# A fused block on eight cores: loads in another order, the second pair's u products directly behind the first pair's, the wide B and C products later, and a new order of all stages

### What is the reference?

```python
u = (x @ in_proj_w.T).reshape(B, T, H, P)
sel = x @ sel_proj_w.T
B_proj = sel[..., :H * N].reshape(B, T, H, N)
C_proj = sel[..., H * N:2 * H * N].reshape(B, T, H, N)
scal = sel[..., 2 * H * N:].reshape(B, T, 3, H)
dt = jax.nn.softplus(scal[:, :, 0] + dt_bias)
lam = jax.nn.sigmoid(scal[:, :, 1])
cum_angle = jnp.cumsum(dt * scal[:, :, 2], axis=1)
B_proj = apply_rope_cumangle(B_proj, cum_angle)
C_proj = apply_rope_cumangle(C_proj, cum_angle)
h = alpha * h + beta * Bx_prev + gamma * Bx_t
y_t = jnp.einsum('bhpn,bhn->bhp', h, Cp_t)
```

### Which lines change?

- Loads: the identity (`mask[:, 0:1]`) is issued ahead of the own tile of pair 0. After the wait for pair 0's first tiles come pair 1's tiles and the other masks, and only then, behind a new wait for pair 1, the bc weights. Pair 2 and 3 wait for the masks instead of for the bc weights. Odd pairs load tiles 1 to 4 first and 5 to 7 with the own tile second.
- xT_hi and xT_lo get a ninth place: the own tile of odd pairs is turned last and lies there (`xT_slot`, `xT_group`, `tiles_of`).
- `u 1 k` follows directly on `u 0 k`; `center_bc` and `z 0 k` come later, with new banks and waits (`z_bank`, `u_free`, `z_free`).
- `zeros` is 128 wide instead of 256, and so are the matmuls of `fill`. Of 12 fills 7 stand before the first `turn` and none between the turns.
- The last bias (`biased[2]`) is added by VectorE instead of GpSimd.
- The list of stages has another order throughout; 40 `warm` stages as before, at other places.

```diff
+            sp.dma_start(mask[:, 0:1], by_name[:, 0:1]).then_inc(ld_ident, 16)
             rows(0, 1, ld_x[0])
-            sp.dma_start(mask[:, 0:1], by_name[:, 0:1]).then_inc(ld_ident, 16)
...
             sp.wait_ge(ld_x[0], 32)
+            pair(1)
+            sp.dma_start(mask[:, 1:], by_name[:, 1:]).then_inc(ld_mask, 16)
+            sp.wait_ge(ld_x[3], 32)
             sp.dma_start(w_raw[:, BC:], bc_w).then_inc(ld_bc, 16)
-            sp.dma_start(mask[:, 1:], by_name[:, 1:]).then_inc(ld_mask, 16)
-            sp.wait_ge(ld_bc, 16)
-            pair(1)
+            sp.wait_ge(ld_mask, 16)
             pair(2)
             pair(3)
...
             def residual(p):
-                add_bias(2, p, x3_dve, b_f)
                 root(2, p)
...
             def stats_of(n, g):
-                dve.wait_ge(ld_x[2 * n + g], 32 - 16 * g)
+                for k in range(2) if n % 2 else (g,):
+                    wait_rows(dve, n, k)
...
             def residual(p):
                 add_product(1, p, ob_pe, bank(p)[:, 2 * P:3 * P], x3_dve)
                 variance(2, p)
+                dve.tensor_tensor(xb[:, p], xres[:, p], b_f[:], ALU.add).then_inc(biased[2], 1)
...
             if n == 1 and k == 0:
-                eng.wait_ge(z_act, 4)
+                eng.wait_ge(u_act, TILES - 1)
...
             def fill(_):
-                pe.matmul(bank(1)[:, 0:256], zeros[:, 0:P], zeros[:, 0:256], start=True, stop=True)
+                pe.matmul(bank(1)[:, 0:P], zeros[:], zeros[:], start=True, stop=True)
```

More of the change, by code:

```diff
@@ L55 @@
 STAGES = """
[L56 to L75, removed]
@@ new lines @@
+u 0 3; u 0 4; stats 0 0; stats 0 1; stats 1 0; turn 1 0; u 0 5; stats 1 1; u 0 6; turn 1 1; u 0 7; u 1 0; dt_a 0; u 1 1; dt_b 0; dt_c 0; beta 0;
+u 1 2; u 1 3; alpha 0; u 1 4; stats 2 0; u 1 5; center_bc 0; stats 2 1; sums 0; angles 0; center_bc 1; u 1 6; weights 0; cosines 0; weigh 0 1;
+weigh 0 2; weigh 0 3; u 1 7; z 0 0; z 0 1; center_bc 2; sum 0 1 0; dt_a 1; sum 0 1 1; sum 0 2 0; sum 0 3 0; dt_b 1; dt_c 1; center_bc 3; sum 0 2 1;
+weigh 0 4; z 0 2; rope 0 0; z 0 3; alpha 1; z 1 0; turn 2 0; turn 2 1; z 1 1; z 1 2; z 1 3; sum 0 3 1; u 2 0; u 2 1; u 2 2; turn_own 0 0; sum 0 4 0;
@@ new lines @@
+sums 1; turn_own 0 1; u 2 3; sum 0 5 0; sum 0 6 0; beta 1; band 0; rope 0 1; weigh 0 5; weigh 0 6; weigh 0 7; angles 1; cosines 1; scores 0;
+sum 0 5 1; sum 0 6 1; sum_out 0 0; sum 0 7 0; sum 0 7 1; weights 1; rope 1 0; weigh 1 1; weigh 1 2; z 2 0; z 2 1; values 0; u 2 4; turn 3 0; u 2 5;
+u 2 6; turn 3 1; u 2 7; sum_out 0 1; sum 1 1 0; z 2 2; rope 1 1; weigh 1 3; z 2 3; turn_own 1 0; u 3 0; sum 1 1 1; u 3 1; sum 1 2 0; weigh 1 4;
+dt_a 2; dt_b 2; dt_c 2; sum 1 3 0; beta 2; u 3 2; band 1; sum 1 2 1; sum 1 3 1; sum 1 4 0; alpha 2; sums 2; turn_own 1 1; ffn_sum 0; u 3 3;
@@ new lines @@
+weigh 1 5; weigh 1 6; scores 1; states 0; sum_out 1 0; stats 3 0; stats 3 1; angles 2; cosines 2; z 3 0; sum 1 5 0; carried 0; sum 1 5 1; z 3 1;
+weights 2; rope 2 0; weigh 1 7; weigh 2 1; sum 1 6 0; values 1; turn_y 0; u 3 4; u 3 5; sum 1 6 1; weigh 2 2; u 3 6; u 3 7; dt_a 3; dt_b 3; alpha 3;
+project 0; dt_c 3; beta 3; z 3 2; z 3 3; weigh 2 3; weigh 2 4; sum 1 7 0; sum 1 7 1; sum 2 1 0; sum 2 1 1; rope 2 1; band 2; sum_out 1 1; sum 2 2 0;
+sum 2 2 1; ffn_in 0; weigh 2 5; turn_own 2 0; ffn_weights 0; sums 3; sum 2 3 0; sum 2 3 1; turn_own 2 1; sum 2 4 0; scores 2; angles 3; cosines 3;
@@ new lines @@
+sum 2 5 0; weigh 2 6; states 1; sum 2 5 1; ffn_turn 0; weights 3; weigh 2 7; ffn_center 0; sum_out 2 0; sum_out 2 1; weigh 3 1; sum 2 6 0; sum 2 6 1;
+weigh 3 2; carried 1; sum 2 7 0; sum 2 7 1; sum 3 1 0; sum 3 2 0; rope 3 0; values 2; turn_y 1; weigh 3 3; sum 3 1 1; ffn 0; weigh 3 4; weigh 3 5;
+weigh 3 6; sum 3 2 1; project 1; sum 3 3 0; sum 3 3 1; sum 3 4 0; sum 3 5 1; sum 3 5 0; qkv_turn 0; rope 3 1; turn_own 3 0; qkv 0; sum 3 6 1; band 3;
+turn_own 3 1; ffn_turn 1; sum 3 6 0; scores 3; ffn_in 1; sum_out 3 0; weigh 3 7; ffn 1; states 2; sum 3 7 0; sum 3 7 1; qkv_turn 1; sum_out 3 1;
@@ new lines @@
+carried 2; qkv 1; early 0; states 3; turn_y 2; values 3; carried 3; project 2; ffn_in 2; ffn_turn 2; turn_y 3; ffn 2; warm 0; warm 1; project 3;
+ffn_turn 3; qkv_turn 2; warm 2; warm 3; ffn_in 3; ffn 3; qkv 2; warm 4; qkv_turn 3; early 1; warm 5; qkv 3; warm 6; warm 7; warm 8; warm 9; warm 10;
+warm 11; warm 12; warm 13; warm 14; warm 15; warm 16; warm 17; warm 18; warm 19; warm 20; warm 21; warm 22; warm 23; warm 24; warm 25; warm 26;
+warm 27; early 2; late_keys 0; soft 0; warm 28; warm 29; warm 30; warm 31; warm 32; late_query 0; norm 0; weigh_values 0; soft 1; weigh_values 1;
```

81 lines of the change are left out of this document (50 added, 31 removed).

### What does the profiler show before the change?

The page is one execution under the profiler, slowest core; times in us unless marked ns, Lnnn a source line. Parts: engine busy times, 40 slices in busy tenths (PEclk is TensorE's granted clock), DMA queues, the critical chain, the costliest instruction groups (busy, mean ns, idle before and its releaser), DMA issues. The chain is left out here.

```text
span 198.6 us, 3674 instructions; the slowest of 8 cores (193.9 to 198.6 us)
## 1 busy us (share of the span) xinstructions
PE 187.9 (95%) x1322; PEld 142.0 (71%) x1322; DVE 157.8 (79%) x377; ACT 92.6 (47%) x199; POOL 38.1 (19%) x72
## 2 busy tenths in 40 slices
PE   7999787999999999999999999999999978899995
PEld 6677476777677867598676458564698966799884
DVE  0616789978999989988999979899985454759982
ACT  2259558647686676357545366323423521111120
POOL 1312261000000000004020008544041155000063
PEclk9999995899999999999999999999999985559999
...
DMA packets 9731, 6.89 MB, mean 35 GB/s; under 512 B 6224, under 2 KB 8688, under 8 KB 9584
## 3 DMA queue, kind: packets, MB, share of 16 engines
...
...
## 5 line engine op out<-in xcount | busy, mean ns | idle before, releaser
L1143 PE MATMUL ps<-wu,x_all 128*128 128x512 f32 x96 | 46.8, 605 | 0.0
L352 DVE TENSOR_TENSOR wu<-u_buf,packed 128x1024 f32<-128x1024 f32 x28 | 33.9, 1234 | 0.7 <-PE ps L1143 0.7
L1029 PE MATMUL ps<-w_hi,xT_hi 128*128 128x268 f32 (+1 forms) x80 | 31.9, 399 | 1.2 <-DVE xT_lo L729 1.1
L511 ACT ACTIVATE u_buf<-ps 128x536 f32<-128x536 f32 (+1 forms) x33 | 20.0, 614 | 16.7 <-PE ps L1031 14.8
L1031 PE MATMUL ps<-w_hi,xT_lo 128*128 128x268 f32 (+1 forms) x80 | 25.4, 318 | 0.0
L1030 PE MATMUL ps<-w_lo,xT_hi 128*128 128x268 f32 (+1 forms) x80 | 25.3, 316 | 0.0
L1143 PEld LDWEIGHTS ps<-wu,x_all 128*128 128x128 f32 x96 | 16.6, 193 | 11.8 <-issue 11.1
L511 ACT ACTIVATE z_raw<-ps 128x512 f32<-128x512 f32 (+2 forms) x34 | 14.7, 459 | 19.4 <-PE ps L1236 12.5
L1029 PEld LDWEIGHTS ps<-w_hi,xT_hi 128*128 128x128 f32 x80 | 15.7, 197 | 7.1 <-issue 5.9
L1030 PEld LDWEIGHTS ps<-w_lo,xT_hi 128*128 128x128 f32 x80 | 15.7, 196 | 3.6 <-issue 3.1
L459 POOL TENSOR_SCALAR rstd<-mv 128x4 f32<-128x4 f32 x8 | 1.6, 202 | 79.1 <-DVE mv L722 78.8
...
## 6 DMA issues: line engine op xcount, KB each, us to landing
...
w_raw<-bc_w SPq DMA_DIRECT2D x1, 1024.0 KB, 8.9
...
w_raw<-us_w ACTq DMA_DIRECT2D x1, 268.0 KB, 5.7
...
```

The costliest lines, as they stand in the source:

```text
L352: return eng.tensor_tensor(wu[:, k % 3].rearrange("p (a c h e) -> p a c h e", a=2, c=2, e=PD), u, by, ALU.mult)
L511: return act.activation(dst, src, ACT.Copy)
L1029: pe.matmul(dst, hi, w_hi[:, w], start=True, stop=False)
L1143: last = pe.matmul(bank(4 - 2 * c + part), x_all[:, tile_of(q, i), :], wu[:, slot, 512 * part:512 * part + 512], start=i == 1, stop=i == PRE)
```

### How fast was the old version?

| | us |
|---|---|
| median of 3 runs | 198.73 (198.53 to 198.84) |
| the profiled execution, its own time | 200.42 |
| its span, slowest core (5) | 198.6 |
| spans of the 8 cores | 193.9 to 198.6 |
| TensorE (PE) busy, core 5 | 187.9 (95%) |
| VectorE (DVE) busy, core 5 | 157.8 (79%) |
| ScalarE (ACT) busy, core 5 | 92.6 (47%) |
| GpSimd (POOL) busy, core 5 | 38.1 (19%) |

### What happened to the run time?

The edit saved 3.1% of the run time.

The changed kernel takes 192.68 us (median of 4 runs, 192.15 to 193.04), against 198.76 for the kernel before beside it (198.53 to 198.84). The ratio is 0.9685, 95% interval 0.9653 to 0.9716: 6.1 us faster, where 3.2 were forecast. Now and then a run is disturbed on a whole die (217.8 us in one run of the changed kernel, 224.0 in one of the kernel before); the ratios leave such runs out. The profiled execution took 193.04 us, its span is 191.3.

The account below looks back on a forecast made before the run. It took TensorE's clock on the last core as part of the bound, with TensorE and VectorE nearly bounding the middle. Main part -3.6 and tail +0.4 gave -3.2 from 198.73: 195.5 us, own forecast 194.0 to 197.0, range 191.5 to 198.2.

Parts of the forecast that it names:

- the prediction's own sign: Listed signs of a wrong prediction, among them the slowest core's low stretch in the tail gone or much longer.
- rival (a): Late low-clock stretch in the tail vanishes on the slowest cores: 190.0 us; chance of all better than forecast 0.2.
- The start, -0.5: Start to first u product: between 2.05 us earlier and 0.6 later, taken as 11.0 us, 0.5 earlier.
- the early bound: First u product at 9.45 us, 2.05 us earlier, with TensorE at the full clock.
- the late bound: First u product at 12.1 us, 0.6 us later, with TensorE at the low clock until then.
- First weighting 2.25 us earlier behind the first u: Chain from first u product to first weighting 2.25 us shorter; first weighting at 29.85 us against 32.60.
- What comes late in its place: B and C weights prepared later: TensorE waits 1.8 us at `z 0 1` and 2.4 at `z 0 3`.
- What counts is how much earlier VectorE comes through: Middle: two engines nearly bound it, TensorE's lead alone is worth about 1 us; main part gains 3.6.
- Loads at nothing: Load reorder: bc weights land at 21 us, needed at 22.1, a cover of 1 us; costed at nothing.
- The tail, +0.4: After project 2: `late_keys` 1.05 us earlier, attention's sum 0.8 later, last products 0.4 earlier; net 0.4 us later.
- (b): Gain at the start eaten by low clock, late bc weights and waits: 197.6 us, or 198.7 unchanged; chance 0.15.
- (c): Slower: the low clock lasts through the block of 34 warms in the tail, +1.9, 200.6 us; chance 0.1.

Follow-up runs that it names:

- e4: Changed kernel with five more fills ahead of the first turn (12 instead of 7): 191.84 us, ratio 0.9525 to the kernel before.
- e5: Changed kernel with the weighting of tile 4 of pair 1 done twice on VectorE: 193.76 us; first weighting to project 2 124.21 to 124.28 us.
- e6: Changed kernel with the turns of pair 3 done three times on TensorE: 194.29 us; first weighting to project 2 125.78 to 125.89 us.
- e3: Kernel before with the changed kernel's start (identity first, shorter fills, statistics later): 202.27 us against 201.07, ratio 1.0145.
- e7: Changed kernel with the old load order (bc weights ahead of pair 1): 198.23 us against 199.14 for the kernel before, ratio 0.9928.
- e1: Changed kernel with the kernel before's stage order from project 2 to the end: 196.24 us, ratio 0.9716 to the kernel before.
- e2: Kernel before with the changed kernel's stage order from project 2 to the end: 198.05 us against 201.07, ratio 0.9801.
- e12: The kernel of e4 measured once more, on the chip of a repeat of the changed kernel: 192.51 us, ratio 0.9646 to the kernel before.

### Why the forecast came out as it did

The sign and the range were right (191.5 to 198.2 holds 192.68). The own forecast, 194 to 197, missed, and by the prediction's own sign it was wrong: the slowest core's long low stretch in the tail is gone. It was rival (a), with 0.2, that came. The middle gained less than forecast and the tail far more, so that the range held because rival (a) was in it, not because the main sum was right.

- **The start, -0.5.** -0.39 on the slowest core, -2.2 on the mean. The forecast held the first `turn` at 6.4; it came at 4.66 to 6.74 (5.40 to 6.54 before). From there to the first u product core 4 took 3.0 us, which is the early bound (3.05), and cores 3, 6 and 7 took 4.7 to 5.0, where the late bound had 5.7. On core 3 TensorE stood still for 2.04 us ahead of the turn, and `center_us` took 1.81 us; on core 7 it was 2.48 and 2.03. Core 6 waited only 0.70 us, but its turn's four records took 1.12 us already, against 0.66 on core 3, and `center_us` 1.99: there the low clock of the first fills had not yet ended, and the wait explains nothing. On the five others, with waits of 0.26 to 1.57 us, `center_us` took 1.07 to 1.14. The Trainium skill, "TensorE: Matmul & The Clock Gate", section "What's actually happening", calls the throttled state the default and says activity releases it. The first 14 records took 3.18 us on core 3, 0.23 each, and its turn after them ran at the full clock, so the trace agrees. The late bound took it that the seven shorter fills release the clock on no core; by the turn they had on seven of eight. e4 shows that five more fills bring all eight to the full clock.
- **First weighting 2.25 us earlier behind the first u: missed.** It was 0.12. To `dt_a 0` it went as forecast (7.82 us, from 8.67). From there to the end of `beta 0` 4.3 us for 3.9. Then `beta 0` ends at 23.2, but TensorE is in its queue of u products and `center_bc 0` until 24.30 and starts the running sums only then; the forecast had it free at 22.5. The angles start 4.4 us behind `beta 0`, not 3.4, and take 0.6 more to the first weighting. Work moved forward on TensorE held up the chain that it was to run beside.
- **What comes late in its place.** The wait at z was forecast as 1.8 us for VectorE's w_lo at `z 0 1`. It was 1.43 at `z 0 0`, for ScalarE's copy of u, which stood behind a table load and two copies:

```profile
27.85 1.28 ACT L608 ACT_TABLE_LOAD   x1
29.15 0.60 ACT L537 ACTIVATE w_raw<-ps 128x512 f32<-128x512 f32 x1
29.64 0.59 ACT L537 ACTIVATE w_hi<-ps 128x512 fp32r<-128x512 f32 x1
30.12 0.63 ACT L537 ACTIVATE u_buf<-ps 128x536 f32<-128x536 f32 x1
```

At `z 0 3` the releaser was right, 0.74 us instead of 2.4. The wait of 0.8 for `rope 0 1` did not occur: TensorE came to `turn_own 0 1` at 52.35, behind its end at 51.74. The last weighting starts 13.2 us ahead of project 2 instead of 12.5: VectorE's lead grew and bought nothing.
- **"What counts is how much earlier VectorE comes through": wrong.** e5 and e6 show that TensorE alone sets the pace where they add their work. On cores at the full clock it takes 124.1 us after and 124.3 before (the earlier trace rows span one with a low stretch, 126.0). From the first u to project 2 such a core took 144.6 before (144.58 to 144.60 on four) and 144.6 to 145.1 after. So the reordering of that part was worth nothing by itself at the full clock. What it gave is that the earlier start survives (e3, e7), and the 1.8 us of the stretch at 30 (126.04 against 124.27), which none of the later kernels with this early part shows, although TensorE still waits there.
- **Loads at nothing.** The bc weights were issued at 12.11 and landed after 5.7 us: 17.8, needed at 23.35, a cover of 5.5 us instead of 1. Costless as an edit, but e7 shows that it carries most of the gain: 77% of it is gone without it.
- **The tail, +0.4: the step that failed most.** From project 2 to the end it was 40.0 us and became 35.1, -4.9, of which 0.69 is the chance of the last store. The forecast kept the low clock until 21.1 us behind `project 2`, as before. The new order behind project 2 took the long stretch away (e1, e2), which gave 4.26 us up to `late_keys`. Core 7 before, without the stretch, needed 13.11 there, so that the order itself gave 0.2 at the full clock, not the 1.05 worked out for the low one. The block of 34 warms just fits at the full clock (8.57 us to `att_sum 0`, on cores 3 and 5 of e12), and with 3.4 us of low clock in it it is 0.35 us too long (8.92). The last products and the store take 13.2 for 13.56, -0.36 for -0.4; e2 has this on two cores with the bias still on GpSimd and e1 lacks it with the bias on VectorE, so it is the order and not the bias.
- **Rivals.** (a) priced the tail at -5.1 (4.7 for the late stretch and 0.4), and -4.9 came; its time of 190.0 took the main part at 3.6 where 2.4 came. (b) is seen in part: waits took the middle's gain. (c) had no case.
